# Router columns beside the output weights in a fused attention and mixture-of-experts kernel

## What was changed

The router's logits are taken apart. h2 @ router_w is rs2 * (x1 @ R) + constant once R, router_w scaled by (1 + cb), is centred so that each of its columns sums to zero. x1 @ R is x @ R (from the turned, normalized x, kept by a copy of ScalarE and multiplied back by its deviation) plus rq * (q @ (wo_g extended)), where eight columns kv * (Wout @ (ga * R)) ride behind the 256 output columns. Setup computes these columns. So the output product has 264 columns, x1 is not turned, and each output tile has its own semaphore step and one of two PSUM banks in turn. The 16 narrow router products now use x and stand between the second and third key-value tiles; the setup of the gate rows is split around the first key-value tile; VectorE takes the statistics of the batch three ahead inside `attended`; the orders of all engines change. In the last two steps TensorE repeats 9 and 12 products, and before the experts 56, whose results are not used.

```diff
-    wo_g = sb("wo_g", [P, C, D])
+    wo_g = sb("wo_g", [P, C, DE])                     # DE = D + E = 264
-    x1T = wmod_sb[:, :, 0:T]
+    xnT = [wmod_sb[:, :, 0:T], wmod_sb[:, :, 2 * D:2 * D + T]]
-    ps_o = ps_qo[:, :, :].rearrange("p a (b d) -> p (a b) d", d=D)
+    ps_o = ps_qo[:, :, 0:DE]
...
 # ScalarE
+            act.activation(dev1[:, m % XDEEP], ln1[:, :], ACT.Exp, scale=0.5)
-        def x1_turned(m, i, par):
-            act.wait_ge(s["x1T_done"], m + 1)
-            act.activation(x1T[:, :, :], ps_T[:, :, :], ACT.Copy).then_inc(s["x1T_ready"], 1)
+        def x_kept(m, i, par):
+            act.wait_ge(s["xT_ready"], m + 1)
+            act.wait_ge(s["hlo_ready"], m + 1)
+            after(act, "xlog_done", m - 1)
+            act.activation(xnT[m % 2], ps_T[:, :, :], ACT.Copy).then_inc(s["xnT_ready"], 1)
...
 # TensorE
         def turn_x(m):
             pe.wait_ge(s["xn_ready"], m + 1)
-            after(pe, "x1T_ready", m - 2)
+            after(pe, "xnT_ready", m)
...
         def q_lengths(m, i, par):
             pe.wait_ge(s["qsq_ready"], m + 1)
-            after(pe, "slog_ready", m)
+            pe.wait_ge(s["xpart_ready"], min(m + 2, B))
...
         def output(m, i, par):
             for j in range(J):
+                if j > 1:
+                    pe.wait_ge(s["x1_tiles"], J * m + j - 1)
+                to = ps_o[:, j % 2]
                 for c in range(C):
-                    pe.matmul(ps_o[:, j], q_hi[:, c, tok], wo_hi[:, c], start=(c == 0), stop=False)
+                    pe.matmul(to, q_hi[:, c, tok], wo_hi[:, c], start=(c == 0), stop=False)
...
-            last.then_inc(s["o_done"], 1)
+                last.then_inc(s["o_tiles"], 1)
-        def x1_turn(m, i, par):
-            pe.wait_ge(s["x1_ready"], m + 1)
-            for j in range(J):
-                for c in range(C):
-                    last = pe.transpose(ps_T[:, c, j * P:(j + 1) * P], x1[:, j, c * P:(c + 1) * P], ident[:, :])
-            last.then_inc(s["x1T_done"], 1)
...
+        def x_logits(m):
+            pe.wait_ge(s["xnT_ready"], m + 1)
+            after(pe, "qln_ready", m - 1)
+            after(pe, "xpart_ready", m)
+            for j in range(J):
+                for c in range(C):
+                    last = pe.matmul(ps_xlog[:, j * E:(j + 1) * E], xnT[m % 2][:, c, j * P:(j + 1) * P],
+                                     router_cb[:, c, m], start=(c == 0), stop=(c == C - 1))
...
-        pipeline(pe, [(x_turned, 2), (kv_tiles, 1), (second_turned, 1), (router_columns, 1), (ranks, -1),
-                      (router_sums_of, 0), (q_lengths, 0), (output, 0), (kv_sums, 1),
-                      (x1_turn, 0), (q_product, 1), (route, 0)], (-1, row_products), (-1, setup_waits))
+        def hold(products):
+            def same_product(m, i, par):
+                if m == B - 1:
+                    for _ in range(products):
+                        pe.matmul(ps_kv[:, 0], hT_hi[:, 1, 0, 0:P], wqkv_hi[:, 0, D:3 * D], start=True, stop=True)
+            return same_product
+
+        pipeline(pe, [(kv_tile(0), 1), (x_turned, 2), (kv_tile(1), 1), (route, 1), (kv_tile(2), 1), (hold(9), 0), (hold(12), -1), (ranks, -1),
+                      (kv_tile(3), 1), (second_turned, 1), (router_columns, 1), (router_sums_of, 1), (second_route, 1),
+                      (q_lengths, 0), (output, 0), (kv_sums, 1), (router_weights, 1), (q_product, 1)],
+                 (-1, row_products), (-1, setup_waits))
...
 # VectorE
+            dve.tensor_tensor(wo_g[:, :, D:DE], router_out[:, :, m],
+                              kv_cols[:, :].unsqueeze(2).broadcast_to([P, C, E]), ALU.mult)
...
         def attended(m, i, par):
             dve.wait_ge(s["rq_ready"], m + 1)
-            dve.wait_ge(s["o_done"], m + 1)
...
             for j in range(J):
-                last = dve.scalar_tensor_tensor(x1[:, j], ps_o[:, j], rq[:, j:j + 1], xt[:, m % XDEEP, j],
-                                                ALU.mult, ALU.add)
-            last.then_inc(s["x1_ready"], 1)
+                dve.wait_ge(s["o_tiles"], J * m + j + 1)
+                dve.scalar_tensor_tensor(x1_log[:, j], ps_o[:, j % 2, D:DE], rq[:, j:j + 1], x_log[:, par, j],
+                                         ALU.mult, ALU.add)
+                dve.scalar_tensor_tensor(x1[:, j], ps_o[:, j % 2, 0:D], rq[:, j:j + 1], xt[:, m % XDEEP, j],
+                                         ALU.mult, ALU.add).then_inc(s["x1_tiles"], 1)
+                if m + 3 < B:
+                    stats_of(m + 3, j)
+
+        def x_part_of(m):
+            dve.wait_ge(s["xlog_done"], m + 1)
+            dve.tensor_tensor(x_part[:, :, :], ps_xlog.rearrange("p (j e) -> p j e", j=J),
+                              dev1[:, m % XDEEP].unsqueeze(2).broadcast_to([P, J, E]),
+                              ALU.mult).then_inc(s["xpart_ready"], 1)
+            dve.tensor_tensor(x_log[:, m % 2], x_part[:, :, :],
+                              router_sums[:, 2, m].unsqueeze(1).broadcast_to([P, J, E]),
+                              ALU.add).then_inc(s["xlog_ready"], 1)
...
-        def logit_rest(m, i, par):
...
 # TensorE, before the experts
         front_over(pe)
+        pe.wait_ge(w1hi_ready, 1)
+        for _ in range(56):
+            pe.matmul(ps_h[:, 0, 0], w1_hi[:, 0, 0, 0:P], w1_hi[:, 0, 0, 0:BLK], start=True, stop=True)
         turn_x(0)
```

More of the change, by code:

```diff
@@ L26 @@
 RW = D + 4
+DE = D + E
 NOTOK = B * T
@@ L241, in attend_and_route @@
     s = {n: sem(n) for n in names}
+    RCOLS, RSUMS, CENTRED, RPARTS = 1, 2, 3, 4
     ZSTORES = ROWS // (P * ZROWS)
@@ L275, in load_x @@
         def load_x(m):
-            after(sp, "x1_ready", m - XDEEP + 1)
+            after_tiles(sp, "x1_tiles", m - XDEEP + 1)
             sp.dma_start(xt[:, m % XDEEP], x_rows[m]).then_inc(x_in[m % XDEEP], 16)
@@ L285, in store_x1 @@
         def store_x1(m):
-            after(sp, "x1_ready", m + 1)
+            after_tiles(sp, "x1_tiles", m + 1)
             sp.dma_start(out_rows[m], x1[:, :, :]).then_inc(x1_out, 16)
@@ L499, in out_weights @@
             act.wait_ge(s["wog_ready"], m + 1)
-            after(act, "o_done", m)
+            after_tiles(act, "o_tiles", m)
             act.activation(wo_hi[:, :, :], wo_g[:, :, :], ACT.Copy).then_inc(s["wohi_ready"], 1)
@@ L507, in q_length @@
             act.wait_ge(s["qln_ready"], m + 1)
-            after(act, "x1_ready", m)
+            after_tiles(act, "x1_tiles", m)
             act.activation(rq[:, :], qln[:, :], ACT.Exp, scale=-0.5).then_inc(s["rq_ready"], 1)
@@ L514, in share_parts, with first_kept, second_kept, opening @@
             act.activation(shares[:, :, :], spread[:, :, :], ACT.Exp).then_inc(s["shares_ready"], 1)
-        def x1_turned(m, i, par):
-            act.wait_ge(s["x1T_done"], m + 1)
-            after(act, "log_done", m)
-            act.activation(x1T[:, :, :], ps_T[:, :, :], ACT.Copy).then_inc(s["x1T_ready"], 1)
+        def x_kept(m, i, par):
+            act.wait_ge(s["xT_ready"], m + 1)
+            act.wait_ge(s["hlo_ready"], m + 1)
+            if m == 1:
+                act.wait_ge(s["rmod_ready"], 1)
+            after(act, "xlog_done", m - 1)
+            act.activation(xnT[m % 2], ps_T[:, :, :], ACT.Copy).then_inc(s["xnT_ready"], 1)
+        def first_kept(m, i, par):
+            if m != 1:
+                x_kept(m, i, par)
+        def second_kept(m, i, par):
+            if m == 0:
+                x_kept(1, 0, 1)
+        def opening(stage):
+            def only(m, i, par):
+                if m < 3:
+                    stage(m, i, par)
+            return only
+        def later(stage):
+            def only(m, i, par):
+                if m >= 3:
+                    stage(m, i, par)
+            return only
+        def wout_turned(m, i, par):
+            if m == 0:
+                act.wait_ge(s["gcols_done"], 1)
+                act.activation(wout_T[:, :, :], ps_s[:, :].rearrange("p (c d) -> p c d", c=C),
+                               ACT.Copy).then_inc(s["woutT_ready"], 1)
         def q_parts(m, i, par):
@@ L588, in router_columns @@
                 mod_columns(4, 3).then_inc(s["rmod_ready"], 1)
+                pe.wait_ge(s["gates_ready"], 1)
+                pe.wait_ge(small_in, 48)
+                for a, g in enumerate((GA, GABOUT)):
+                    for c in range(C):
+                        at = 160 + (a * C + c) * B
+                        pe.transpose(ps_m[:, at:at + B], gate_rows[:, g, c * P:(c + 1) * P], ident[0:B, 0:B])
+                for c in range(C):
+                    for f in range(C):
+                        last = pe.transpose(ps_s[:, c * D + f * P:c * D + (f + 1) * P],
+                                            wout_sb[:, f, c * P:(c + 1) * P], ident[:, :])
+                last.then_inc(s["gcols_done"], 1)
         def router_sums_of(m, i, par):
             if m == 0:
-                pe.wait_ge(s["kvc_ready"], 1)
-                pe.wait_ge(s["rsums_ready"], 1)
```

(85 more changed lines are left out.)

168 lines of the change are left out of this document (92 added, 76 removed).

## The computation

```python
# x: (16, 512, 256); mod = silu(c) @ wmod -> sa, ca, ga, sb, cb, gb, one row of 256 per batch
h = layernorm(x) * (1 + ca) + sa
q, k, v = split(h @ Wqkv + bqkv)             # 256 columns each
q, k = q / norm(q), k / norm(k)
kv = sum(k * v, over tokens)                 # one row of 256 per batch
x = x + ga * ((q * kv) @ Wout + bout)        # called x1 in the kernel
h = layernorm(x) * (1 + cb) + sb
scores = softmax(h @ router_w)               # 8 experts
weights, experts = top_k(scores, 2)
# each expert takes at most 1024 tokens per choice, in token order
y = gelu(h @ w1[e]) @ w2[e]                  # 256 -> 1024 -> 256
x = x + gb * (sum over both choices of weight * y + bias)
```

## The kernel as it stood

| | us |
|---|---|
| median of 3 runs | 1163.24 |
| lowest, highest | 1158.27, 1165.08 |
| the profiled execution, its own time | 1156.91 |
| its span in the trace | 1155.2 |
| TensorE busy (share of the span) | 1093.8 (95%) |
| VectorE busy | 719.1 (62%) |
| ScalarE busy | 557.8 (48%) |
| GpSimd busy | 622.2 (54%) |

### One profiled run, no edit

How to read it: one execution, slowest core, us unless ns; L and a number is a source line. 1 busy time by engine, 2 the same in 40 slices (tenths; PEclk the granted TensorE clock), 3 DMA queues, 4 the chain that set the end, 5 groups by cost and what they waited for, 6 DMA issues and landing times.

```text
span 1155.2 us, 17474 instructions
## 1 busy us (share of the span) xinstructions
PE 1093.8 (95%) x6134; PEld 930.3 (81%) x6134; DVE 719.1 (62%) x1775; ACT 557.8 (48%) x901; POOL 622.2 (54%) x661
## 2 busy tenths in 40 slices
PE   6899999999996299999999999999999999999995
PEld 4788888888886288888888888888888888888884
DVE  7478887888776256556556556656655655655553
ACT  4567676676753254345334434434444434533430
POOL 1015354463545833747557557575574574755745
PEclk9999999999996599999999999999999999999998
DMA  8996756756764623324323422432432432322311
GB/s 311 362 309 187 187 171 156 200 152 161 219 131 136 215 66 128 100 86 142 114 77 103 162 87 91 165 109 72 154 117 76 152 105 88 110 74 80 104 57 72
DMA packets 55575, 161.42 MB, mean 140 GB/s; under 512 B 11317, under 2 KB 19976, under 8 KB 53440
## 3 DMA queue, kind: packets, MB, share of 16 engines
q0 software_dynamic: 29184, 83.40, 26.1%
q1 hardware_dynamic: 26304, 76.91, 18.8%
HBM read 101.61 MB, written 67.83 MB: 147 GB/s over the span
## 4 chain that ended last, share of the span: by engine, by line
PE 83%; DVE 8%; issue 3%; POOL 2%; DMA 1%; ACT 1%; SPq 0%; DVEq 0%; POOLq 0%
PE ps_y L1291 19%; PE ps_h L1279 10%; PE ps_h L1277 10%; PE ps_h L1278 10%; PE ps_y L1293 10%; PE ps_s L673 3%; PE ps_s L705 3%; PE ps_x L1263 3%; DVE x L922 2%; PE ps_kv L630 2%; PE ps_T L697 2%; PE ps_qo L686 2%; PE ps_kv L631 2%; PE ps_kv L632 1%; PE ps_qo L647 1%
## 5 line engine op out<-in xcount | busy, mean ns | idle before, releaser
L1291 PE MATMUL ps_y<-w_parts,g_hi 128*128 128x512 f32 x1024 | 365.9, 396 | 0.7 <-issue 0.7
L1334 DVE TENSOR_TENSOR g_lo<-g,g_hi 128x1024 fp32r<-128x1024 f32 x128 | 156.8, 1225 | 303.2 <-ACT g_hi L1238 303.2
L1234 ACT ACTIVATE g<-ps_h 128x1024 f32<-128x1024 f32 x128 | 131.2, 1025 | 406.2 <-PE ps_h L1279 406.2
L1293 PE MATMUL ps_y<-w_parts,g_lo 128*128 128x256 f32 x1024 | 287.3, 281 | 0.0
L1188 POOL DMA_INDIRECT out_dram<-y,ids x128 | 141.0, 1101 | 202.4 <-DVE y L1356 168.4
L1291 PEld LDWEIGHTS ps_y<-w_parts,g_hi 128*128 128x128 f32 x1024 | 192.3, 188 | 44.1 <-issue 1.0
L382 POOL DMA_INDIRECT expert_in<-h,row x128 | 135.9, 1062 | 163.0 <-DVE h L962 89.6
L1277 PE MATMUL ps_h<-xT_hi,w_hi 128*128 128x512 f32 x512 | 202.1, 395 | 2.5 <-DVE xT_lo L1316 2.5
L1279 PE MATMUL ps_h<-xT_hi,w_lo 128*128 128x512 f32 x512 | 202.6, 396 | 0.0
L1278 PE MATMUL ps_h<-xT_lo,w_hi 128*128 128x512 f32 x512 | 202.0, 395 | 0.0
L1293 PEld LDWEIGHTS ps_y<-w_parts,g_lo 128*128 128x128 f32 x1024 | 192.4, 188 | 3.8
(11 more groups left out here) (174 smaller groups left out, 1689.1 us busy)
## 6 DMA issues: line engine op xcount, KB each, us to landing
expert_in<-zeros SPq DMA_DIRECT2D x16, 1040.0 KB, 17.3
xin<-expert_in SPq DMA_DIRECT2D x32, 520.0 KB, 3.6
w_raw<-in_L_ffn_w SPq DMA_DIRECT2D x16, 1024.0 KB, 6.4
xt<-in_L_attn_x SPq DMA_DIRECT2D x16, 512.0 KB, 6.3
xt<-gates_dram POOLq DMA_DIRECT2D x16, 512.0 KB, 9.6
out_dram<-x SPq DMA_DIRECT2D x16, 512.0 KB, 5.0
out_dram<-gates_dram POOLq DMA_DIRECT2D x16, 512.0 KB, 7.6
gates<-gates_dram SPq DMA_DIRECT2D x16, 384.0 KB, 6.1
```

Of the source, the lines that this page charges most:

```text
L1234: act.activation(g[:, q % 2], ps_h[:, q % 2], ACT.Gelu_apprx_tanh).then_inc(g_ready, 1)
L1291: pe.matmul(to, g_hi[:, par, f, rows], w2_parts[:, w, f].rearrange("p a d -> p (a d)"), start=(f == 0), stop=False)
L1293: last = pe.matmul(to_rest, g_lo[:, par, f, rows], w2_parts[:, w, f, 0], start=False, stop=(f == FC - 1))
L1334: dve.tensor_tensor(g_lo[:, m % 2, 2 * q:2 * q + 2], g[:, q % 2], g_hi[:, m % 2, 2 * q:2 * q + 2].bitcast(F32), ALU.subtract).then_inc(glo ...
```

## Forecast, written ahead of the run

The prediction took TensorE to bound the kernel where the change acts, with VectorE close behind. Its terms summed as 19 + 4 + 4 - 3 = 24 us of gain, so 1139 us, range 1124 to 1152.

## Measured

The edit saved 0.68% of the run time.

The changed kernel takes 1153.01 us in the median of 10 runs (1149.86 to 1155.54) against 1163.38 us before. The ratio is 0.9932, with a 95% interval of 0.9915 to 0.9950: faster by 0.7%, some 8 us (the two medians lie 10.4 us apart; the kernel before spreads over 9 us, so the ratio is the better figure). The prediction was 1139 us with a range of 1124 to 1152, so the direction was right and the gain came out at about a third of the 24 us forecast.

What follows compares the result with a forecast made beforehand.

Steps and rivals of the forecast that it cites:

- 1.2 us a batch, 19 us in all: Middle batches: 1.2 us taken of a possible 1.8 to 2 us a batch, 16 x 1.2 = 19 us.
- The turn of x1: Middle batches on TensorE: removing the eight turns of x1 saves 1.1 us a batch.
- The wait for x1: Middle batches: writing x1 tile by tile beside the output product hides perhaps 0.7 us of TensorE's wait.
- become the bound: Rival: VectorE bounds at about 20 us a batch and repeats run at half clock, 1172 us; slower had chance 0.05.
- 2 us for the longer setup: Start of the kernel: the longer router setup was charged at 2 us.
- 4 us at the end of the pipeline: Last batch: turn, copy and router products leave the path to the last logits; 4 us left after x1's statistics.
- The path named: Path to the last logits: loses the turn, 1.80 us, the copy and the router products, 3.60 us.
- 4 us from the repeated products, less 1: Held clock saves some 2 us of front work and 2 us of first expert products; 1 us charged for overshoot.
- The experts' part: Expert blocks: no term beyond some 2 us from first expert products at 0.23 us each in place of 0.43.

## Review

### Why the prediction was right in its direction and wrong in its size

The forecast was 1139 us, 24 us less than before; the kernel takes 1153.0 us in place of 1163.4, by the ratio of the runs 0.7%, some 8 us, less. The main cause of the gain is the shorter middle batch: TensorE bounds it, and it went from 20.67 to 19.51 us, 16.2 us over the thirteen batches from the third to the last. The main cause of the shortfall is the start: the third batch comes 11.7 us later than before, where the prediction charged 2. Of that, 6.35 us come back when wide products keep TensorE busy through a 3.98 us wait in the setup, after which its clock had fallen to 1.2 GHz; the rest is in part the longer router setup itself. In the traces the account is 16.2 - 11.7 = 4.5 us ahead at the last batch, 5.7 at the first expert block, 3.0 at the last block and 2.8 at the end.

- **1.2 us a batch, 19 us in all.** Right per batch (1.16 us), and partly by luck. Over the thirteen batches of the steady stretch that is 16.2 us; the first three batches gain nothing. The turn of x1 was named as 1.1 us; from its start to the next product's it is 0.85, and put back alone it cost 0.65 us a batch and 8 us of time (1161.1 us), since part of it falls into waits that exist anyway. The wait for x1 was guessed at 0.7 us and was 0.28 (the column sums went from 1.98 to 1.70 us), because sixteen column sums of 1.70 us already covered the 1.67 us in which VectorE writes x1. The fill, the narrow router products placed between the key-value tiles, gave 0.44 us, and the output product took 0.53 us more, mostly by waits for its two banks. The terms were off both ways and their sum was not. VectorE, at 72 of 80 us, did not become the bound.
- **2 us for the longer setup.** This is the step that failed most: it measured 11.7 us. TensorE waits 3.98 us for VectorE's router parts, its clock halves, and the first column sums, the router products and the first query products run at half speed, 13.8 us at 1.2 GHz between 30 and 60 us; a second dip of 6.6 us follows two groups of narrow products. With 20 wide products in and behind that wait, whose results nobody reads, the kernel took 1147.7 us, the first dip was gone and the third batch came 6.35 us earlier, which shows the clock's part. With the chain that makes the router columns left out it took 1148.3 us and the third batch came 5.8 us earlier. The time at 1.2 GHz from 30 to 90 us fell there too, from 20.4 to 13.8 us, so some 3.3 of the 5.8 us are clock (an estimate) and the rest is the chain's own length. The 5.3 us of the debt that the held clock leaves were not separated further. The prediction priced the added operations and not what TensorE's wait for them does to the clock.
- **4 us at the end of the pipeline.** The path named did get shorter: the last write of rows for the experts starts at 366.3 us in place of 376.2, 9.9 us earlier. But the first block lands only 5.7 us earlier, of which 4.5 were there at the last batch's column sums: the shorter path and the repeats in the last two steps, forecast at 6 us together, give 1.2. GpSimd scatters eight pieces a batch, most of them 1.28 us from start to start; it begins the last batch's at 377.1 us in place of 380.3, since the batch before it is still in its queue. The step missed that GpSimd's queue, filled by the rows of the last batch but one, and not the last logits, sets the landing.
- **4 us from the repeated products, less 1.** They gave 2.1 us in all (1155.1 us without them, with intervals that overlap), and in the traces 0.6 us of the difference is there before the repeats act. The 9 and 12 in the last two steps bring the landing 2.8 us forward. The 56 ahead of the experts cost 1.2 us in the traces of the changed kernel and of the kernel without them: they end 3.2 us before the block lands, the clock is at half when it lands, and the first block runs at half speed to 398 us. In three variants with the same 56 repeats the block landed 2.5 to 2.7 us behind them, its turn ran at full clock and they gained 0.3 us. With 70 in their place the kernel took 1152.1 us, and after the next wait, 2.46 us for the high and low halves of the block, the same products ran at half speed.
- **The experts' part.** It was taken as unchanged. From the fourth block on a block takes 23.22 us in the traces of the changed kernel and of all six variants of it, and 23.16 us in the one trace of the kernel before; over the blocks that is 1.7 us of loss. The program is the same there and the granted clock is 1.00 in both, so what makes it stays open. The first three blocks lose another 1.0 us, behind the 56 repeats.
- **The runs beside the trace.** The traces differ by 2.8 us and the runs by 8 to 10. The kernel before varies between 1156 and 1167 us with its granted clock (0.973 to 0.965 of full) and its traced execution, 1156.9 us, lies near the lower end. The changed kernel varies less. A difference of 0.006 in the mean clock is 2 x 0.006 x 1160 = 14 us at 1.2 GHz and so up to 7 us of time, as large as that spread; so a part of the measured gain is likely clock that the kernel before loses at times; where is not known. That is argued from the runs' mean clocks; no trace shows such an execution.

### What to carry to other kernels

Where TensorE bounds a stretch, price a change by what each instruction takes from one start to the next, waits included, and then look at every place where TensorE now stands idle or does only narrow products for some us: there the clock may halve and double the price of all that follows. Groups of one-column and eight-column products belong between wide ones, not behind each other. Products that only hold the clock helped in the setup, where they filled one wait and work followed at once. Ahead of the experts another wait came right after them, and they bought little or cost time even where they filled the first one whole. And when a path to a hand-over gets shorter, look which engine's queue is next: here it was GpSimd's scatters, and they were held up by the batch before.

### What the runs showed of the hardware that was not expected

The clock halved although TensorE was never idle for more than 1.4 us. With sixteen products of 8 columns directly ahead of sixteen of 1 column, the granted clock was 0.86 over the middle batches and the batch took 23.6 us; with the wide products of two key-value tiles between the two groups it was 1.00 and 19.51 us. Only these products and the two small VectorE operations that take their results were moved, and the time went from 1153.0 to 1213.9 us; an estimated 3.3 us of the 4.1 us a batch are the clock (22 of 80 us at half speed), and new waits of TensorE for VectorE, 1.5 us a batch, come with them. In the changed kernel the two groups stand together once, in the setup of the second batch, with no wait over 0.38 us near them, and the clock fell there too. The Trainium skill's page "TensorE: Matmul & The Clock Gate", section "HAM oscillation — how this bites in real kernels", names long idle gaps of TensorE as what brings the clock down. The setup of this kernel agrees with it; the moved products go further, since they halved the clock with the engine nearly always busy by the profile, and there the measurement decides.
